# A four-layer graph network on one core: another order of the prologue, low parts of weights on GpSimd, constant matmuls in the last ticks

## The chip, the cores and the metric

The kernel runs on one core of one Trainium2 chip. The metric is the device time of one execution in microseconds (us), lower is better. The engines of the core run their own instruction streams and meet at semaphores: PE (TensorE, matmuls; PEld are its weight loads), DVE (VectorE), ACT (ScalarE), POOL (GpSimd), and SP, whose queue issues the DMAs.

## The reference

There are 32 graphs with 256 nodes and 256 features, each with a 256x256 adjacency. Four layers follow one another, each added to its input and layer-normalised:

```python
x = _layernorm(x + _L0_gnn_ref(x, adj, ...))   # adj * exp(q k^T), normalised by row, times value
x = _layernorm(x + _L1_gnn_ref(x, adj, ...))   # attention by leaky_relu(sj + si); relu(sum_k T^k x Wk[k] + bk[k]), K = 3
x = _layernorm(x + _L2_gnn_ref(x, adj, ...))   # hypergraph convolution, relu, layer norm (gamma, beta), convolution, + x
x = _layernorm(x + _L3_gnn_ref(x, adj, ...))   # relu([x, adj x / deg] W^T)
```

All values are float32. Query, key and value weights, Wk, W1 (256 to 512), W2 (512 to 256), W3 and all bias vectors are inputs.

## The kernel before

**Arithmetic.** A float32 product is made of three matmuls in the type fp32r: each operand is split into a high part (the rounded value) and a low part (the rest), and high x high, high x low and low x high are added in PSUM (`product`, or `high_terms` and `low_terms` where one half of an operand comes late). High parts are made mostly by ACT (`high_part`, L452), low parts by POOL (L349) and DVE (L772). The one-off products of weights use plain float32 matmuls (`plain`, L1095).

**Pipeline.** `walk` runs ticks k = 0, 1, 2, ... on each engine. `run(op, lag)` in a tick does step `op` for graph k - lag, so that a graph passes layer 0 in tick k, layer 1 in k + 1, layer 2 in k + 2 and k + 3, layer 3 in k + 3 and k + 4. In each tick an engine does its steps in the written order of its own `tick` function; that order is all that sets the order of work. There is no planner. Ticks 0 to 3 fill the pipeline; ticks 32 to 36 drain it.

**Steps spoken of.** Layer 0: `v` (value), `t` (query-key product on x), `sT` (scores), `pv`, `z0`, `stats0`, `x1` (normalised output); `gram` is the product of the 0/1 adjacency with its scaled self, which layer 2 uses; it needs `HTb` from ACT, which needs `binv` from DVE. Layer 1: `x1T` (transpose), `y2` (its last two columns are sj and si, read by `scol` on DVE), `siT`, `e1`, `T`, `y10`, `z1`, `z2`. Layer 2: `uT`, `h`, `y`, `ss`, `u2`. Layer 3: `x3T`, `yab`, `ag`.

**Prologue.** SP first issues the loads: xT of graph 0, Wkey, bq, bkey, WvT, Wq, bv, the adjacency and x of graph 0, nine loads for layer 1 (semaphore `ld_layer1`), six for layer 2 (`ld_layer2`: gamma, beta, W2, W1, b1, b2), two for layer 3. Weights are staged in buffers that the pipeline uses later (`st_...`).
PE folds weights before graph 0: Wq and Wkey are multiplied into one matrix (`mm_qk`), the bias vectors into columns and a scalar (`mm_c`, `mm_qk_col`, `mm_bqbk`). DVE splits the results (`split`, L674 to L676). `p_mm` counts PE's results, `p_rep` the operands that DVE repeats or scales, `p_hi` ACT's high parts, `p_done` what DVE has finished.
In tick 0 PE also does `fold_layer1` (after `sT`) and `fold_layer2` (after `pv`, before `gram`). DVE does `layer1_operands`, `layer1_biases`, `layer1_weights` after `t_lo`; `layer1_folded` and `layer2_operands` before `z0`; and `layer2_folded`, `layer2_split`, `layer2_weights`, `layer3_weights` after `stats0`. ACT makes wk_hi, w1_hi and w3_hi (`layer1_high` L461, `layer2_high` L467, `layer3_high` L471).

Of the kernel before, what the change touches and what calls it, by code (L numbers as in the profile page):

```python
# [38 lines left out]
def build_graph_stack(nc, A):  # L39
# [10 lines left out]
    with ctx:  # L50
# [163 lines left out]
        p_done = sem("p_done")  # L214

        st_wq, st_wk = R2[:, 0:2, :], R2[:, 2:4, :]
# [10 lines left out]
        mm_qk, mm_c = bank(3, 0), ps[3][:, 1, 0:DT]  # L229
# [3 lines left out]
        bq_col, bk_col = cols[:, 0:2], cols[:, 2:4]  # L233
# [12 lines left out]
        def _(sp):  # L246
# [13 lines left out]

            load("xT", xT, ld_xT, 0)
            weights(ld_score, (st_wk, tiles(A["Wkey"])), (bq_col, column(A["bq"], DT)), (bk_col, column(A["bkey"], DT)))
            weights(ld_value, (st_vT, tiles(A["WvT"])))
            weights(ld_qk, (st_wq, tiles(A["Wq"])))
# [73 lines left out]
        def _(pool):  # L338
# [17 lines left out]

            def xT_lo(g, at, loaded):
                pool.wait_ge(s["xT_hi"], at())
                low_part(RA0[:, 1], xT[g % 2][:, :, :], RA0[:, 0], "xT_lo")
# [28 lines left out]
            def w1_lo(g, at, loaded):  # L388
# [39 lines left out]
            def tick(run, k):  # L428
# [3 lines left out]
                run(w1_lo, 2)  # L432
# [6 lines left out]
                run(xb, 0)  # L439
                run(u_lo, 2)  # L440
# [9 lines left out]
        def _(act):  # L450
# [168 lines left out]
            def tick(run, k):  # L619
# [17 lines left out]
                if k == 0:  # L637
                    act.wait_ge(p_done, 4)
# [3 lines left out]
                run(y2_hi, 1)  # L642
                run(t_hi, 0)
                if k == 0:
                    layer1_high()
# [4 lines left out]
                if k == 0:  # L650
                    layer2_high()
# [3 lines left out]
                run(pT_hi, 0)  # L655

# [3 lines left out]
        def _(dve):  # L660
# [19 lines left out]
            dve.wait_ge(ld_score, 16 * 3)  # L680
            dve.wait_ge(p_const, 1)
            repeat(rep_bk, bk_col, DT).then_inc(p_rep, 1)
            dve.wait_ge(p_mm, 1)
            step(dve.tensor_copy(v_hi[:, :, D], mm_c))
            dve.tensor_tensor(v_lo[:, :, D], mm_c, v_hi[:, :, D].bitcast(F32), ALU.subtract)
            dve.wait_ge(ld_value, 16)
            split(v_hi[:, :, 0:D], v_lo[:, :, 0:D], st_vT).then_inc(p_done, 1)
            dve.wait_ge(p_mm, 2)
            dve.tensor_copy(qk_col[:, :], mm_qk_col).then_inc(p_done, 1)
            split(qk_hi[:, :, :], qk_lo[:, :, :], mm_qk).then_inc(p_done, 1)  # L690
            dve.wait_ge(p_mm, 3)
            dve.tensor_copy(bqbk[:, :], mm_bqbk).then_inc(p_done, 1)
            for lo_zero in [Y[:, 1, :, D:DY] for Y in (Y0, Y1, Y3)] + [w2_lo[:, :, D:DY]]:
                dve.memset(lo_zero.bitcast(F32), 0.0)
# [4 lines left out]
            for hi_zero in [Y[:, 0, :, D + 1:DY] for Y in (Y0, Y1, Y3)] + [w2_hi[:, :, D + 1:DY]]:  # L699
                dve.memset(hi_zero.bitcast(F32), 0.0)  # L700
            dve.wait_ge(p_done, 4)
# [667 lines left out]
```

## Time and profile before

| what | value |
|---|---|
| median of 3 runs | 989.82 us (986.1, 989.82, 990.14) |
| the profiled execution's own time | 987.89 us |
| its span, first to last instruction | 986.1 us |
| PE busy | 933.9 us, 95% |
| DVE, ACT, POOL busy | 789.4, 686.0, 675.3 us |
| mean granted TensorE clock | 0.980 |

The span is counted from the first instruction; times of rows are from there. The profiled execution's own time is 1.8 us more than its span. The granted clock is 1.00 at 2.4 GHz and 0.50 at 1.2 GHz.

### The profile page before, as it was taken

The page shows a single profiled execution, that of the slowest core. Times are in us where ns is not written, and L with a number is a line of the kernel's source. Part 1 is how long each engine was busy: PE and PEld are TensorE (multiplying, and loading weights), DVE is VectorE, ACT ScalarE, POOL GpSimd, SP SyncE. Part 2 cuts the span into 40 slices and gives each one's busy share as a digit, 9 for nine tenths or more (in the row PEclk, how much of TensorE's full clock was granted, in tenths as well). Part 3 has the DMA queues.
Part 4 walks back from the last instruction along what each step waited for, and adds up shares of the span by engine and source line. Part 5 has one row for each costly group of instructions (what it writes and reads, how often), then busy time and mean ns, then how long its engine had stood idle before and what let it go on. Part 6 is the DMA issues. An engine that isn't in the chain of part 4 may idle for free.

```text
span 986.1 us, 20384 instructions
## 1 busy us (share of the span) xinstructions
PE 933.9 (95%) x6904; PEld 889.7 (90%) x6904; DVE 789.4 (80%) x2973; ACT 686.0 (70%) x1410; POOL 675.3 (68%) x713
## 2 busy tenths in 40 slices
PE   6678999999999999999999999999999999999873
PEld 5568999999999999999999999999999999999872
DVE  3666788888888888888888888888888888888754
ACT  2256678777777777777777777777777777777631
POOL 1245787777777877777778777777787777777641
PEclk9799999999999999999999999999999999999986
DMA  8111212132222112222222212222212123111100
GB/s 250 33 49 60 60 49 49 50 71 67 68 71 60 59 48 51 71 71 65 71 69 51 60 38 71 65 71 71 71 49 66 32 70 88 38 49 38 29 11 22
DMA packets 72408, 59.95 MB, mean 61 GB/s; under 512 B 15600, under 2 KB 71920, under 8 KB 72304
## 3 DMA queue, kind: packets, MB, share of 16 engines
q1 hardware_dynamic: 72304, 58.65, 21.4%
q8 instruction: 55, 0.90, 0.6%
q14 instruction: 49, 0.40, 0.2%
HBM read 50.21 MB, written 8.42 MB: 59 GB/s over the span
## 4 chain that ended last, share of the span: by engine, by line
PE 91%; DVE 5%; ACT 2%; issue 1%; POOL 1%; DMA 0%; SPq 0%; POOLq 0%; DVEq 0%; ACTq 0%
PE ps L1082 46%; PE ps L1089 23%; PE ps L1071 14%; PE ps L1180 3%; PE ps L1173 1%; PE ps L1168 1%; PE ps L1095 1%; PE ps L1269 1%; PE ps L1207 1%; DMA cols<-in_bkey 0%; DVE sm L757 0%; DVE wk_lo L723 0%; ACT X L457 0%; DVE Y L772 0%; ACT RA L452 0%
## 5 line engine op out<-in xcount | busy, mean ns | idle before, releaser
L353 POOL TENSOR_TENSOR sm<-sm,minus_half 128x2 f32<-128x2 f32 x128 | 100.5, 785 | 113.1 <-DVE sm L768 111.6
L1082 PE MATMUL ps<-Y,RB 128*128 128x258 f32 x768 | 111.9, 289 | 9.1 <-DVE Y L772 5.8
L457 ACT ACTIVATE X<-Z,sm 128x256 f32<-128x256 f32 x190 | 103.7, 597 | 17.0 <-DVE Z L1009 10.5
L1082 PEld LDWEIGHTS ps<-Y,RB 128*128 128x128 f32 x768 | 99.4, 192 | 10.3 <-DVE Y L772 6.5
L757 DVE BATCH_NORM_STATS2 sm<-Z 128x6 f32<-128x256 f32 x256 | 95.7, 416 | 2.3
L349 POOL TENSOR_TENSOR RB<-E,RB 128x512 fp32r<-128x512 f32 x64 | 82.9, 1296 | 6.5 <-ACT RB L452 6.3
L1071 PE MATMUL ps<-wk_hi,RA 128*128 128x512 f32 x256 | 85.6, 396 | 0.2 <-DVE Y L772 0.2
L349 POOL TENSOR_TENSOR RL<-R,RH 128x1024 fp32r<-128x1024 f32 (+1 forms) x32 | 75.6, 2361 | 2.3 <-ACT RH L452 2.3
L452 ACT ACTIVATE Y<-ps 128x512 fp32r<-128x512 f32 x96 | 57.5, 599 | 26.2 <-DVE K L898 24.5
L1082 PE MATMUL ps<-RA,RB 128*128 128x256 f32 x512 | 71.6, 282 | 4.3 <-ACT RB L485 3.1
L349 POOL TENSOR_TENSOR RB<-U,RB 128x512 fp32r<-128x512 f32 x32 | 41.6, 1299 | 49.2 <-ACT RB L452 49.2
L772 DVE TENSOR_TENSOR Y<-ps,Y 128x512 fp32r<-128x512 f32 x96 | 65.7, 685 | 10.9 <-ACT Y L452 8.9
L1082 PEld LDWEIGHTS ps<-RA,RB 128*128 128x128 f32 x512 | 67.1, 188 | 8.0 <-ACT RB L485 3.7
L452 ACT ACTIVATE RA<-ps 128x512 fp32r<-128x512 f32 x64 | 38.3, 598 | 47.2 <-PE ps L1180 47.2
L452 ACT ACTIVATE GB<-ps 128x512 fp32r<-128x512 f32 x32 | 19.2, 599 | 67.5 <-PE ps L1173 67.5
L1089 PE MATMUL ps<-Y,RB 128*128 128x258 f32 x384 | 63.3, 288 | 0.4 <-POOL RB L349 0.4
L1082 PE MATMUL ps<-w_lo,RH 128*128 128x258 f32 x256 | 63.4, 284 | 0.0
L1082 PE MATMUL ps<-w_hi,RH 128*128 128x258 f32 x256 | 63.1, 282 | 0.0
L1082 PE MATMUL ps<-RB,w_hi 128*128 128x256 f32 x256 | 61.7, 281 | 1.1 <-DVE Z L978 1.1
L1082 PE MATMUL ps<-RB,w_lo 128*128 128x256 f32 x256 | 61.7, 281 | 0.0
L349 POOL TENSOR_TENSOR RA<-R,RA 128x512 fp32r<-128x512 f32 x32 | 41.6, 1300 | 24.7 <-ACT RA L452 24.7
L1071 PEld LDWEIGHTS ps<-wk_hi,RA 128*128 128x128 f32 x256 | 48.4, 189 | 10.4 <-DVE Y L772 0.4
(197 smaller groups left out, 3235.2 us busy)
## 6 DMA issues: line engine op xcount, KB each, us to landing
A<-in_adjT SPq DMA_DIRECT2D x96, 256.0 KB, 3.4
xT<-in_xT SPq DMA_DIRECT2D x32, 256.0 KB, 2.7
x<-in_x SPq DMA_DIRECT2D x32, 256.0 KB, 3.0
out_x<-O SPq DMA_DIRECT2D x32, 256.0 KB, 2.2
w_bc<-deg_rows SPq DMA_DIRECT2D x32, 128.0 KB, 4.4
st_w<-in_W2T SPq DMA_DIRECT2D x1, 512.0 KB, 6.0
st_w<-in_W1T SPq DMA_DIRECT2D x1, 512.0 KB, 6.0
deg_rows<-sm SPq DMA_DIRECT2D x32, 1.0 KB
```

The lines of the kernel that those rows point to most:

```text
L349: pool.tensor_tensor(lo, full, hi.bitcast(F32), ALU.subtract).then_inc(s[done], 1)
L353: pool.tensor_tensor(rstd(l, g), veps(l, g), minus_half[:, :], ALU.pow).then_inc(s["rs" + l], 1)
L452: act.activation(hi, full, ACT.Copy).then_inc(s[done], 1)
L457: last = act.activation(dst[:, t, :], src[:, t, :], ACT.Identity, bias=nbias(l, g)[:, t:t + 1], scale=rstd(l, g)[:, t:t + 1])
L757: last = dve.bn_stats(stats(l, g, t), src[:, t, :])
L772: dve.tensor_tensor(lo, full, hi.bitcast(F32), ALU.subtract).then_inc(s[done], 1)
L1071: last = pe.matmul(out, lhs(k, a), rhs(k, b), start=(k == 0 and m == 0), stop=(k == kt - 1 and m == 2))
L1082: pe.matmul(out, lhs(i, k, a), rhs(i, k, b), start=(i % per_bank == 0 and k == 0 and m == 0), stop=False)
L1089: last = pe.matmul(out, lhs(i, k, a), rhs(i, k, b), start=False, stop=((i + 1) % per_bank == 0 and k == kt - 1))
L1095: last = pe.matmul(out, lhs(k), rhs(k), start=(k == 0), stop=(k == kt - 1))
L1168: pe.matmul(ps[0][:, i, 0:DY], HT[:, k, tl(i)], HTb[:, 0, k, :], start=(k == 0), stop=False)
L1180: last = pe.transpose(bank(layer, 0)[:, d, tl(j)], X[:, j, tl(d)], ident[:, :])
```

## The change

Prologue, loads: Wkey, Wq, bq are loaded first and counted by `ld_score`, then bkey (`ld_qk`), then xT and WvT. Wkey is staged in E1. Wq is staged with a row pitch of 258 columns, and bq lies in column 256 of it.
Prologue, PE: twelve matmuls of `ones` by `ones` stand before the first wait. The Wq and bq products are one product of 257 columns. The scalar `mm_bqbk` comes before `mm_qk_col`.
DVE: splits the value weights before it waits for PE; makes the high part of qk, then bqbk, then the low part, the memsets, and qk_col last. `layer2_operands` moves up to just after `layer1_biases`, before `binv`; `layer1_folded` moves behind `stats0` and takes the low part of Wk[2] with it; the other two low parts of Wk, `layer2_folded` and the high part of W2 (`layer2_high`) move behind `x1T_lo`. The low parts of W1, W2 and W3 leave DVE.
POOL: `later_weights`, four subtractions in tick 1 after `xb`, makes them.
ACT: wk_hi moves behind `eT`, w1_hi behind `pT_hi`, of tick 0.
PE: `fold_layer2` moves from before `gram` to behind it. In ticks 33, 34 and 35 `busy` multiplies the constants `v_hi` into a PSUM bank that nothing reads any more: 33 matmuls in tick 33, 53 in tick 34 and 10 in tick 35, in nine groups.

```diff
@@ -258,10 +262,10 @@
                     for dst, src in pairs:
                         sp.dma_start(dst, src).then_inc(done, 16)
 
+            weights(ld_score, (st_wk, tiles(A["Wkey"])), (st_wq, tiles(A["Wq"])), (bq_col, column(A["bq"], DT)))
+            weights(ld_qk, (bk_col, column(A["bkey"], DT)))
             load("xT", xT, ld_xT, 0)
-            weights(ld_score, (st_wk, tiles(A["Wkey"])), (bq_col, column(A["bq"], DT)), (bk_col, column(A["bkey"], DT)))
             weights(ld_value, (st_vT, tiles(A["WvT"])))
-            weights(ld_qk, (st_wq, tiles(A["Wq"])))
             weights(ld_bv, (bv_bc[:, :], A["bv"].partition_broadcast(P)))
             load("adjT", A0, ld_A0, 0)
             load("x", x, ld_x, 0)
@@ -354,6 +358,15 @@
                 pool.wait_ge(s["rs" + l], at())
                 pool.tensor_tensor(nbias(l, g), neg_mean(l, g), rstd(l, g), ALU.mult).then_inc(s["nb" + l], 1)
 
+            def later_weights():
+                pool.wait_ge(p_hi, 3)
+                for h in range(2):
+                    pool.tensor_tensor(w3_lo[:, h * DT:(h + 1) * DT, :], st_w3[h],
+                                       w3_hi[:, h * DT:(h + 1) * DT, :].bitcast(F32), ALU.subtract).then_inc(p_low, 1)
+                pool.tensor_tensor(w1_lo[:, :, :], st_w1[:, :, :], w1_hi[:, :, :].bitcast(F32), ALU.subtract).then_inc(p_low, 1)
+                pool.wait_ge(p_done, 6)
+                pool.tensor_tensor(w2_lo[:, :, 0:D], st_w2, w2_hi[:, :, 0:D].bitcast(F32), ALU.subtract).then_inc(p_low, 1)
+
             def xT_lo(g, at, loaded):
                 pool.wait_ge(s["xT_hi"], at())
                 low_part(RA0[:, 1], xT[g % 2][:, :, :], RA0[:, 0], "xT_lo")
@@ -385,7 +398,7 @@
                 pool.wait_ge(s["T_hi"], at())
                 low_part(RB1[:, 1], E1[:, :, :], RB1[:, 0], "T_lo")
 
-            def w1_lo(g, at, loaded):
+            def w1_lo_step(g, at, loaded):
                 pool.wait_ge(s["w1_hi"], at())
                 low_part(RA1[:, 1], R1[:, 0:2, :], RA1[:, 0], "w1_lo")
 
@@ -429,7 +442,7 @@
                 run(xT_lo, 0)
                 run(rs4, 5)
                 run(aT_lo, 4)
-                run(w1_lo, 2)
+                run(w1_lo_step, 2)
                 run(rs0, 1)
                 run(r_lo, 3)
                 run(rs1, 2)
@@ -437,6 +450,8 @@
                 run(x2_lo, 2)
                 run(yf_lo, 3)
                 run(xb, 0)
+                if k == 1:
+                    later_weights()
                 run(u_lo, 2)
                 run(T, 1)
                 run(rs3, 3)
@@ -635,24 +650,26 @@
                 run(x2, 2)
                 run(x2_hi, 2)
                 if k == 0:
-                    act.wait_ge(p_done, 4)
+                    act.wait_ge(p_done, 2)
                 run(v_hi_step, 0)
                 run(yf_hi, 3)
                 run(zs, 1)
                 run(y2_hi, 1)
+                if k == 0:
+                    act.wait_ge(p_done, 4)
                 run(t_hi, 0)
-                if k == 0:
-                    layer1_high()
                 run(u_hi, 2)
                 run(e1, 1)
                 run(aT_hi, 3)
                 run(eT, 0)
                 if k == 0:
-                    layer2_high()
+                    layer1_high()
                 run(T_hi, 1)
                 run(y1_sb, 1)
                 run(x3, 3)
                 run(pT_hi, 0)
+                if k == 0:
+                    layer2_high()
 
             walk(B, tick, 6)
 
@@ -677,19 +694,18 @@
 
             for half in (v_hi, v_lo):
                 dve.memset(half[:, :, D + 1:DY].bitcast(F32), 0.0)
-            dve.wait_ge(ld_score, 16 * 3)
+            dve.wait_ge(ld_qk, 16)
             dve.wait_ge(p_const, 1)
             repeat(rep_bk, bk_col, DT).then_inc(p_rep, 1)
+            dve.wait_ge(ld_value, 16)
+            split(v_hi[:, :, 0:D], v_lo[:, :, 0:D], st_vT)
             dve.wait_ge(p_mm, 1)
             step(dve.tensor_copy(v_hi[:, :, D], mm_c))
-            dve.tensor_tensor(v_lo[:, :, D], mm_c, v_hi[:, :, D].bitcast(F32), ALU.subtract)
-            dve.wait_ge(ld_value, 16)
-            split(v_hi[:, :, 0:D], v_lo[:, :, 0:D], st_vT).then_inc(p_done, 1)
+            dve.tensor_tensor(v_lo[:, :, D], mm_c, v_hi[:, :, D].bitcast(F32), ALU.subtract).then_inc(p_done, 1)
+            step(dve.tensor_copy(qk_hi[:, :, :], mm_qk))
             dve.wait_ge(p_mm, 2)
-            dve.tensor_copy(qk_col[:, :], mm_qk_col).then_inc(p_done, 1)
-            split(qk_hi[:, :, :], qk_lo[:, :, :], mm_qk).then_inc(p_done, 1)
-            dve.wait_ge(p_mm, 3)
             dve.tensor_copy(bqbk[:, :], mm_bqbk).then_inc(p_done, 1)
+            dve.tensor_tensor(qk_lo[:, :, :], mm_qk, qk_hi[:, :, :].bitcast(F32), ALU.subtract).then_inc(p_done, 1)
             for lo_zero in [Y[:, 1, :, D:DY] for Y in (Y0, Y1, Y3)] + [w2_lo[:, :, D:DY]]:
                 dve.memset(lo_zero.bitcast(F32), 0.0)
             for edge in [HTb[:, a, :, N + 1:DY] for a in range(2)]:
@@ -698,6 +714,8 @@
                 dve.memset(hi_one.bitcast(F32), 1.0)
             for hi_zero in [Y[:, 0, :, D + 1:DY] for Y in (Y0, Y1, Y3)] + [w2_hi[:, :, D + 1:DY]]:
                 dve.memset(hi_zero.bitcast(F32), 0.0)
+            dve.wait_ge(p_mm, 3)
+            dve.tensor_copy(qk_col[:, :], mm_qk_col).then_inc(p_done, 1)
             dve.wait_ge(p_done, 4)
 
             def layer1_operands():
@@ -713,13 +731,14 @@
                 dve.wait_ge(p_mm, 4)
                 dve.tensor_tensor(e_const[:, :], mm_const, ab_col, ALU.add)
                 step(dve.tensor_copy(wk_hi[:, :, K - 1, D:DY], mm_s))
-                dve.tensor_tensor(wk_lo[:, :, K - 1, D:DY], mm_s, wk_hi[:, :, K - 1, D:DY].bitcast(F32),
+                dve.tensor_tensor(wk_lo[:, :, K - 1, D:DY], mm_s, wk_hi[:, :, K - 1, D:DY].bitcast(F32), ALU.subtract)
+                dve.wait_ge(p_hi, 1)
+                dve.tensor_tensor(wk_lo[:, :, K - 1, 0:D], st_kw[K - 1], wk_hi[:, :, K - 1, 0:D].bitcast(F32),
                                   ALU.subtract).then_inc(p_done, 1)
                 dve.wait_ge(p_done, 5)
 
             def layer1_weights():
-                dve.wait_ge(p_hi, 1)
-                for k in range(K):
+                for k in range(K - 1):
                     dve.tensor_tensor(wk_lo[:, :, k, 0:D], st_kw[k], wk_hi[:, :, k, 0:D].bitcast(F32), ALU.subtract)
 
             def layer2_operands():
@@ -728,11 +747,6 @@
                 for k in range(HT_):
                     last = dve.tensor_scalar(gam_w2[:, k, :], st_w2[:, k, :], gam_col[:, k:k + 1], None, ALU.mult)
                 last.then_inc(p_rep, 1)
-
-            def layer2_weights():
-                dve.wait_ge(p_hi, 2)
-                dve.tensor_tensor(w1_lo[:, :, :], st_w1[:, :, :], w1_hi[:, :, :].bitcast(F32), ALU.subtract)\
-                    .then_inc(p_done, 1)
 
             def layer2_folded():
                 dve.wait_ge(p_mm, 5)
@@ -742,15 +756,8 @@
                                                     ALU.mult, ALU.add)
                 step(last)
 
-            def layer2_split():
-                split(w2_hi[:, :, 0:D], w2_lo[:, :, 0:D], st_w2)
-
-            def layer3_weights():
-                dve.wait_ge(p_hi, 3)
-                for h in range(2):
-                    last = dve.tensor_tensor(w3_lo[:, h * DT:(h + 1) * DT, :], st_w3[h],
-                                             w3_hi[:, h * DT:(h + 1) * DT, :].bitcast(F32), ALU.subtract)
-                last.then_inc(p_done, 1)
+            def layer2_high():
+                dve.tensor_copy(w2_hi[:, :, 0:D], st_w2).then_inc(p_done, 1)
 
             def layer_norm_stats(src, l, g, at):
                 for t in range(NT):
@@ -1026,7 +1033,7 @@
                 if k == 0:
                     layer1_operands()
                     layer1_biases()
-                    layer1_weights()
+                    layer2_operands()
                 run(z3, 3)
                 run(stats3, 3)
                 run(z4, 4)
@@ -1037,16 +1044,10 @@
                 run(other_hidden, 2)
                 run(x3T_lo, 3)
                 run(w1, 1)
-                if k == 0:
-                    layer1_folded()
-                    layer2_operands()
                 run(z0, 0)
                 run(stats0, 0)
                 if k == 0:
-                    layer2_folded()
-                    layer2_split()
-                    layer2_weights()
-                    layer3_weights()
+                    layer1_folded()
                 run(sqs, 2)
                 run(other_hidden_lo, 2)
                 run(h1, 1)
@@ -1056,6 +1057,10 @@
                 run(x2b, 2)
                 run(other_x2, 1)
                 run(x1T_lo, 0)
+                if k == 0:
+                    layer1_weights()
+                    layer2_folded()
+                    layer2_high()
                 run(hstat, 2)
                 run(yb_lo, 3)
                 run(scol, 0)
@@ -1096,18 +1101,21 @@
                 return last
 
 
+            pe.wait_ge(p_const, 1)
+            for _ in range(12):
+                pe.matmul(ps[3][:, 1, 0:P], ones[:, :], ones[:, :], start=True, stop=True)
+
             pe.wait_ge(ld_score, 16 * 3)
             for d in range(DT):
-                last = plain(mm_c[:, d:d + 1], lambda k: st_wk[:, k, tl(d)], lambda k: bq_col[:, k:k + 1], DT)
+                last = plain(mm_qkc[:, d, :], lambda k: st_wk[:, k, tl(d)], lambda k: st_wqb[:, k, 0:D + 1], DT)
             last.then_inc(p_mm, 1)
             pe.wait_ge(ld_qk, 16)
-            for d in range(DT):
-                plain(mm_qk[:, d], lambda k: st_wk[:, k, tl(d)], lambda k: st_wq[:, k, :], DT)
+            pe.wait_ge(p_rep, 1)
+            plain(mm_bqbk, lambda k: rep_bk[:, k, :], lambda k: bq_col[:, k:k + 1], DT).then_inc(p_mm, 1)
+
             for d in range(DT):
                 last = plain(mm_qk_col[:, d:d + 1], lambda k: st_wq[:, k, tl(d)], lambda k: bk_col[:, k:k + 1], DT)
             last.then_inc(p_mm, 1)
-            pe.wait_ge(p_rep, 1)
-            plain(mm_bqbk, lambda k: rep_bk[:, k, :], lambda k: bq_col[:, k:k + 1], DT).then_inc(p_mm, 1)
 
             def fold_layer1():
                 pe.wait_ge(p_rep, 2)
@@ -1118,9 +1126,14 @@
 
             def fold_layer2():
                 pe.wait_ge(p_rep, 3)
+                pe.wait_ge(p_done, 5)
                 pe.wait_ge(ld_layer2, 16 * 6)
                 plain(mm_w2b, lambda k: rep_bet[:, k, :], lambda k: st_w2[:, k, :], HT_)
                 plain(mm_w2_sum, lambda k: ones[:, :], lambda k: gam_w2[:, k, :], HT_).then_inc(p_mm, 1)
+
+            def busy(out, count):
+                for _ in range(count):
+                    pe.matmul(out, v_hi[:, 0, 0:P], v_hi[:, 0, 0:D], start=True, stop=True)
 
             pe.wait_ge(p_const, 3)
 
@@ -1310,30 +1323,48 @@
                 if k == 1:
                     pe.wait_ge(p_done, 5)
                 run(y2, 1)
+                if k == 34:
+                    busy(bank(0, 1)[:, 0], 6)
+                if k == 35:
+                    busy(bank(0, 1)[:, 0], 10)
                 run(ag, 4)
                 run(siT, 1)
                 run(uT, 2)
                 if k == 0:
                     pe.wait_ge(p_done, 3)
                 run(t, 0)
+                if k == 34:
+                    busy(bank(0, 1)[:, 0], 8)
                 run(u2, 3)
                 run(sT, 0)
                 if k == 0:
                     fold_layer1()
+                if k == 1:
+                    pe.wait_ge(p_done, 6)
                 run(y10, 1)
                 if k == 2:
-                    pe.wait_ge(p_done, 6)
+                    pe.wait_ge(p_low, 4)
+                if k == 33:
+                    busy(bank(0, 1)[:, 0], 7)
                 run(h, 2)
+                if k == 33:
+                    busy(bank(0, 1)[:, 0], 11)
+                if k == 34:
+                    busy(bank(0, 1)[:, 0], 34)
                 run(x3T, 3)
                 run(z1, 1)
                 run(pv, 0)
-                if k == 0:
-                    fold_layer2()
-                if k == 3:
-                    pe.wait_ge(p_done, 7)
+                if k == 33:
+                    busy(bank(0, 1)[:, 0], 4)
+                if k == 34:
+                    busy(bank(0, 1)[:, 0], 5)
                 run(yab, 3)
                 run(z2, 1)
                 run(gram, 0)
+                if k == 0:
+                    fold_layer2()
+                if k == 33:
+                    busy(bank(0, 1)[:, 0], 11)
                 run(y, 2)
                 run(x1T, 0)
                 run(ss, 2)
```

## Rows read from the trace of the kernel before

**Rows 1.** The page: busy us, share and instructions; one costly group.
```profile
PE 933.9 (95%) x6904; PEld 889.7 (90%) x6904; DVE 789.4 (80%) x2973; ACT 686.0 (70%) x1410; POOL 675.3 (68%) x713
...
L349 POOL TENSOR_TENSOR RL<-R,RH 128x1024 fp32r<-128x1024 f32 (+1 forms) x32 | 75.6, 2361 | 2.3 <-ACT RH L452 2.3
```

**Rows 2.** Chain of waits, steady part: start us, us, what.
```profile
105.60 2.80 PE ps L1071 x12
133.71 2.80 PE ps L1071 x12
```

**Rows 3.** Chain of waits, fill.
```profile
6.18 7.84 PE ps L1095 x28
...
18.60 1.66 PE ps L1071 x12
...
30.57 5.61 PE ps L1095 x16
...
43.44 2.06 PE ps L1082 x8
...
48.73 0.21 DVE sm L882
```

**Rows 4.** Busy time by window, PE: window, length, busy, granted clock, DMA share, GB/s.
```profile
30.00:31.00 1.00, 0.43 (x1) 0.50 0.74 249
...
971.00:972.00 1.00, 1.00 (x4) 0.50 0.50 177
```

**Rows 5.** DMA issues (KB each, us from issue to landing), and one issue in time.
```profile
b_bc<-in_b SPq DMA_DIRECT2D x1, 128.0 KB, 5.7
R<-in_Wq SPq DMA_DIRECT2D x1, 256.0 KB, 4.2
cols<-in_bq SPq DMA_DIRECT2D x1, 1.0 KB, 3.5
...
15.24 0.51 SPq L259 DMA_DIRECT2D b_bc<-in_b  x1
```

**Rows 6.** Timeline of the fill: start us, us, what [idle before, releaser].
```profile
24.06 1.75 DVE L723 TENSOR_TENSOR wk_lo<-YF,wk_hi 128x512 fp32r<-128x512 f32 x1
25.74 0.68 DVE L723 TENSOR_TENSOR wk_lo<-Z,wk_hi 128x512 fp32r<-128x512 f32 x1
26.34 0.20 DVE L843 TENSOR_SCALAR sm<-sm 128x1 f32<-128x1 f32 x2
27.44 0.15 DVE L714 TENSOR_TENSOR e_const<-ps,cols 128x1 f32<-128x1 f32 x1
27.61 1.23 PE L1089 MATMUL ps<-Y,RB 128*128 128x258 f32 x4 [0.41 <-POOL RB L349]
30.43 0.16 DVE L818 RECIPROCAL sm<-ps 128x2 f32<-128x2 f32 x1
32.85 0.20 DVE L768 TENSOR_SCALAR sm<-sm 128x1 f32<-128x1 f32 x2
37.98 0.69 DVE L675 CAST w_hi<-st_w 128x1024 fp32r<-128x1024 f32 x1
53.44 1.29 POOL L382 TENSOR_TENSOR E<-E,A 128x512 f32<-128x512 f32 x1 [18.12 <-ACT E L542]
```

**Rows 7.** Timeline of the drain, PE.
```profile
925.35 0.40 PE L1082 MATMUL ps<-w_hi,RA 128*128 128x512 f32 x1
928.11 1.11 PE L1082 MATMUL ps<-RA,RB 128*128 128x256 f32 x8
947.43 0.66 PE L1180 MATMUL ps<-ident,X 128*128 128x128 f32 x4 [1.51 <-ACT X L457]
967.14 1.11 PE L1180 MATMUL ps<-ident,X 128*128 128x128 f32 x4 [5.06 <-ACT X L457]
968.94 0.79 PE L1082 MATMUL ps<-w_hi,RA 128*128 128x512 f32 x1 [0.69 <-ACT RA L452]
975.77 1.53 PE L1082 MATMUL ps<-Y,RB 128*128 128x258 f32 x8 [1.90 <-DVE Y L772]
```

More of the change, by code:

```diff
@@ L214, in build_graph_stack @@
         p_done = sem("p_done")
-        st_wq, st_wk = R2[:, 0:2, :], R2[:, 2:4, :]
+        p_low = sem("p_low")
+        st_wk = E1[:, :, :]
+        st_wqb = R2[:, :, :].rearrange("p t n -> p (t n)")[:, 0:DT * DY].rearrange("p (k n) -> p k n", n=DY)
+        st_wq, bq_col = st_wqb[:, :, 0:D], st_wqb[:, :, D]
         gam_w2 = R2
@@ L227, in build_graph_stack @@
         rep_bet = R3[:, :, :].rearrange("p t (a n) -> p (t a) n", a=2)
-        mm_qk, mm_c = bank(3, 0), ps[3][:, 1, 0:DT]
+        mm_qkc = ps[3][:, :, 0:D + 1]
+        mm_qk, mm_c = mm_qkc[:, :, 0:D], mm_qkc[:, :, D]
         mm_s = ps[2][:, 1, 0:2 * DT].rearrange("p (t c) -> p t c", t=DT)
@@ L232, in build_graph_stack @@
         mm_w2b, mm_w2_sum = bank(2, 0)[:, 1], bank(3, 1)[:, 1]
-        bq_col, bk_col = cols[:, 0:2], cols[:, 2:4]
+        bk_col = cols[:, 2:4]
         awj_col, awi_col = cols[:, 4:6], cols[:, 6:8]
```

## The prediction

> **What bounds the kernel now.** I read the busy table first: TensorE (PE) is busy 95% of the span, VectorE 80%, the others 70% or less [rows 1]. An average over a fill, a steady part and a drain says little about a change that touches only fill and drain, so the chain of waits came next. In the steady part the same piece, the twelve 512-column matmuls of one graph's y10, returns 28.11 us later (133.71 - 105.60), and every piece between is PE [rows 2]. That period is PE's own work. The diff leaves the steady ticks alone: four low parts move, and every busy() is tied to a tick from 33 on. So the gain has to come from before about 80 us or after about 930 us.
>
> The fill's chain [rows 3] has two places that are no steady work. (a) Fold matmuls in float32 from 6.18 for 7.84 us, after which v of graph 0 starts; its t starts at 18.60. (b) A second fold of 5.61 us from 30.57, and then, from 36.18, VectorE alone with weight work (W2's fold and cast, and four groups of low parts); only then v of graph 1 at 43.44, and the columns sj and si of graph 0 at 48.73. From there tick 1 is a normal tick. The time of that 48.73 event is what the fill is worth: whatever it gains, all later ticks gain.
>
> In the drain PE waits for others: 1.51 us before one transpose, 5.06 before the last, 1.90 before the last aggregation [rows 7]. After such waits the granted clock is at its lower level, 0.50, which is 1.2 GHz against 2.4 [rows 4].
>
> **The change, part by part: the fill.**
>
> Front. The DMA that PE needs first is now the third issued; bq stood third too and landed 3.5 us after issue at 1.74 (slots on SP's queue are 0.5 us apart), so 5.2 instead of 6.18 [rows 3, 5]. The twelve constant matmuls before it (24 half-records of 128 columns) take, by the 5.61 us that sixteen of 256 columns took with the clock half low and half high, about 24 x 0.175 = 4.2 us from about 1.05, to 5.3: they end as the load lands. Bounds: all low, 5.3 us (to 6.4); all high, 3 us, which the load hides. c is now the 257th column of the qk product: 20 half-records remain of 28. At the low clock that is 7.84 less 1.8 = 6 us, at the high one about 3.5. v needs xT and WvT too, now fifth and sixth in the queue: 3.27 + 4.2 (the sixth slot's time to landing, that of Wq before) = 7.5 [rows 5], then VectorE's cast and subtraction, then c's column: about 9.3. PE is done with its folds at 8.9 (high) to 12.7 (low, with constants to 6.4). I take v at 9.3 to 10 and t at about 13.3 against 18.60 [rows 3], 5 us earlier.
>
> The DVE queue then meets a new wait. layer2_operands stands before binv and z0, and waits for all six layer-2 loads. The last, b2 spread over the partitions, is issued at 15.24 and lands 5.7 us on, at 20.94 [rows 5]; SP's queue ahead of it holds the same DMAs in another order. VectorE, done with t_lo and layer 1's biases near 18, waits about 3 us. Queued behind: binv, z0, stats0, layer1_folded, and through them HTb, x1, gram. So most of the front's 5 us is swallowed here, and it is needed only so that pv of graph 0 is ready near 24.6 (before it ended at 28.84, t's start plus 10.2 [rows 3, 6], so about 23.5 now). From 20.94 the sum is:
> - layer2_operands and layer1_folded's three small operations together: 30.43 - 27.44 = 2.99; binv 27.44 - 26.34 = 1.10; z0 and stats0 32.85 + 0.20 - 30.43 = 2.62; one wk_lo, which moved in before p_done 5, 0.68 [rows 6]. Sum 7.39, to 28.3.
> - The second fold waits for that p_done 5, and stands behind gram now, not ahead of it: 5.61 (all high 4.1, all low 7.1) [rows 3, 4], to 33.9.
> - x1's transpose and its evacuation: 1.80 at the low clock less 0.45 = 1.35 [rows 7]; x1T_lo 0.68, two wk_lo 1.36; then the folded W2 and its cast, 37.98 + 0.69 - 36.18 = 2.49 [rows 3, 6]; semaphores about 0.2. Sum 6.1, to 40.1.
> Beside it PE does v(1) and y2(0), 5.3 us when low (48.73 - 43.44) [rows 3], from about 34.7 to 40.0 at worst: just covered. So sj and si come at 40.1 instead of 48.7: **8.6 us**. Without the b2 wait it would be 2.8 more.
>
> GpSimd's four subtractions: two of 1.3 us, and two of 1024 columns at 2.36 [rows 1], 7.3 us on GpSimd's queue in tick 1. The first three need p_hi 3 (near 30.4) and end near 35.4; w2_lo waits for p_done 6, 40.1 to 42.5. Behind them wait T(0), pT(1), and the rest. T(0) needs e1; T began at 53.44 before, 4.7 us after the 48.73 event [rows 3, 6], so 44.8 now. Cost nothing, with 2.4 us of cover; if e1 were ready at once it would cost 2.4. VectorE's saved w2, w1 and w3 low parts are already out of the sum above.
>
> One row bears on where they stand: a 512-column subtraction on VectorE took 1.75 us where its twin took 0.68, while GpSimd worked on its own tensors [rows 6]. By the Trainium skill (SBUF — State Buffer, section "SBUF: two separate sides") a VectorE operation with two SBUF inputs and a GpSimd operation take a shared port pair as a lock for the whole instruction; the trace agrees with this one, 1.07 us. By it the v_lo split beside xT_lo would lose up to 1 us, swallowed by the b2 wait, and wk_lo at 36 would meet w1_lo only if that slipped by 1 us.
>
> **The drain.** A busy() matmul has 256 columns. yab, twelve of 512, takes 928.11 - 925.35 = 2.76 us at the high clock, so 0.115 each; at the low, yab took 975.77 - 968.94 - 1.90 = 4.93, so 0.205 each [rows 7]. There are 96: 11.0 us or 19.7. At the high clock they fit the waits they stand in: 11 = 1.27 in 1.51, 34 = 3.9 in 5.06, 10 = 1.15 in 1.90 [rows 7]. What they give if the clock stays up:
> - yab(30), low before: about 1.6 us earlier, but then eleven constants (1.27) stand between it and y(31): 0.3 left. The eight before u2(31) delay only its first half; the second waits for GpSimd anyway.
> - last transpose 1.11 - 0.66 = 0.45; last yab 4.93 - 2.76 = 2.17; the last aggregation, twelve of 258 columns, is half a yab, 2.48 against 1.39, of which I take 1.0 since its start was still high [rows 7].
> Sum 3.9; I take **3.7**, since a part may stay low.
> The bounds here: the clock does not hold and the constants run at 0.205: the groups overrun their waits by about 0.5, 0.8, 0.2, 1.0, 1.0, 1.9, 0.4 and 0.2, about 6 us lost; or it holds everywhere and the y(31) part gains a further 1.
>
> The Trainium skill (TensorE: Matmul & The Clock Gate, section "HAM oscillation — how this bites in real kernels") has it that idle stretches make the array fall to half rate again and that filling them avoids it; the rows above agree. The same page (section "What's actually happening") says that the moment of the change moves from run to run. That speaks against counting every stretch, and would make the gain differ by a us or two between executions.
>
> **Sum.** 8.6 + 3.7 = 12.3. The profiled execution took 987.89 (span 986.1, 1.8 around it): 975.6. The three timed runs were 986.1, 989.82 and 990.14; the profiled one lies 1.9 below their median, so I put the median of the new kernel 0.9 higher, at **976.5**.
>
> **The rivals.**
> 1. The constants don't pay: the clock falls despite them, or they stand in the way. For it: PE's waits there are long and the eleven before y(31) have no wait of their own. Against: every group but those is shorter than its wait. Drain 0 to -6 instead of +3.7: 980 to 986, 981 taken. Chance 0.15.
> 2. The fill gives less: PE stays at the low clock through the front (v at 12.7, t 3 us later than taken, past the b2 cover) or the whole second fold is low (1.5). For it: before, PE was fully busy from 6.18 and the matmuls of the front were still at the low spacing. Fill 4 to 5.5: 980. Chance 0.13.
> 3. More: layer 2's loads don't hold VectorE, since the queue drains sooner with other targets, or the low-clock stretch in tick 1's tail goes as well: 2 to 3 more, 972.5. Chance 0.07.
> 4. Slower than before. The steady part is only at 28.11 because the other engines run ahead of PE. If the shorter fill leaves GpSimd (w2_lo till 42.5) or VectorE short of that lead, ticks keep gaps like those PE still had between 84 and 99, 2.2 us in one tick. The price is 2.2 a tick; it decides from the sixth such tick: six make 13.2, 988.8, ten 997.6. Against: VectorE has 15% and GpSimd 25% of a tick free, so the lead builds in one or two ticks. Chance 0.03.
> 5. It doesn't do what it says: SP's order gives no earlier landing and warm matmuls change nothing; then only the weight work's move counts, with the b2 wait in front of it: fill 6, drain 0, 983. Chance 0.04.
>
> The forecast keeps 0.58. **Range 970.5 to 984**: the second fold (+-1.5), tick 1's clock (+1.7 if the wait for VectorE lets it fall, -2.2 if the low stretch there goes), the drain (-1 to +5). A measurement of this kernel can tell about 0.5%, 4.9 us: faster below 984.9. Of rival 1 its upper end and of rival 4 half lies above. Faster 0.91, same 0.07, slower 0.02.
>
> **What would show it.** v of graph 0 near 9.5 and t near 13.3. VectorE idle before rep_bet till near 21, released by b2's DMA. Second fold from 28.3, sj and si at 40.1. GpSimd's w2_lo just after that, e1 later than its end. Period 28.11. From graph 31's y on, granted clock 1.00 through both last yab, the last one 2.8 us long. Wrong if sj and si come later than 43, if PE waits for GpSimd's T in tick 1, or if a group of constants ends after what it waits beside.

## The result and the profile after

The changed kernel takes 977.24 us (median of 4 runs, 974.07 to 980.26) against 989.54 before (4 runs). The ratio of the runs is 0.9891, 95% interval 0.9864 to 0.9919: 8 to 13.5 us faster, 10.8 by the ratio. Forecast: 976.5, with 970.5 to 984 as range. A second set on one chip gave 978.1 against 987.4, ratio 0.991 (0.9894 to 0.9926), so nearer 9 us than 12. One reason for the 12.3 between the first medians is the sample of the kernel before: three of its four runs took 989.3 to 990.1, while of its 46 runs in the later sets only nine took 989 or more.

The profiled execution is the slowest of the four (980.26, span 978.4), 7.7 us under the span before. First the fill. The chain of waits of the changed kernel (start us, us, what), which answers to [rows 3]:

```profile
1.06 4.51 PE ps L1106 x24
5.58 2.97 PE ps L1100 x20
...
10.09 1.21 PE ps L1087 x8
...
13.92 2.92 PE ps L1076 x12
...
30.04 4.50 PE ps L1100 x16
...
36.34 2.06 DVE wk_lo L742 x2
...
40.70 0.15 DVE sm L888
...
48.43 3.01 PE ps L1076 x12
...
99.89 2.80 PE ps L1076 x12
```

v starts at 10.1, t at 13.9, the second fold at 30.0, and sj and si come at 40.7 to 40.9, where [rows 3] has 48.7. That is 7.9 us between these two profiles; how far one profile of the kernel before can be trusted there is taken up under the drain's constants on it. In steady state y10 stands at 99.89 against 105.60 [rows 2], only 5.7 earlier: tick 1, from sj to y10 of the next graph, lost 2.2 us. The granted clock and the matmuls show where. Windows of the changed kernel, PE alone (window, length, busy, granted clock, DMA share, GB/s):

```profile
12.00:14.00 2.00, 0.20 (x2) 0.50 1.03 325
...
42.00:44.00 2.00, 2.00 (x11) 0.50 0.13 47
```

It was low from about 42 to 49, after PE had waited from 37.8 for VectorE; before, that stretch of the tick ran high. t and sT of graph 1 took 2.82 and 2.93 us here, 1.67 and 1.70 in a second profile of the same kernel, where the clock stayed at 1.00. The steady part kept its period: y10 of graph 31 is at 912.07, and 99.89 to 912.07 is the same 812.2 us as 105.60 to 917.75 before.

The drain, chain of waits of the changed kernel; it answers to [rows 7]:

```profile
912.07 3.06 PE ps L1076 x12
...
930.39 2.09 PE ps L1087 x8
932.48 0.86 PE ps L1094 x4
933.34 1.71 PE ps L1087 x8
...
944.41 2.11 PE ps L1087 x8
946.52 0.92 PE ps L1094 x4
947.45 1.31 PE ps L1136 x11
...
962.53 0.67 PE ps L1193 x4
...
963.87 2.11 PE ps L1087 x8
965.98 0.93 PE ps L1094 x4
...
968.80 1.24 PE ps L1087 x8
970.03 0.49 PE ps L1094 x4
```

Read it against [rows 7]: the last transpose is at the high clock (0.67 for 1.11), so are the last yab, 3.04 us (963.87 to 966.91), and the last aggregation, 1.73; L1136 are the constants. The eleven before y(31) are on the chain by themselves, for 1.31 us. From the last y10 matmul on, the execution took 63.7 us against 65.7, so 2.0 us came from the drain. Of the ticks before, ag(29) and uT(31) were still low, 930 to 936: no constants stand there.

### The profile page after: what moved, and what is told of

It is laid out like the page before. It is cut to its first block, busy times and chain, and to the rows that moved or that the text cites. A ratio compares the mean times of both kernels' runs of the same rounds, so it can differ in the third digit from the quotient of the medians.

```text
span 978.4 us, 20611 instructions
## 1 busy us (share of the span) xinstructions
PE 943.4 (96%) x7016; PEld 901.8 (92%) x7016; DVE 786.8 (80%) x2969; ACT 685.9 (70%) x1410; POOL 682.1 (70%) x717
## 3 DMA queue, kind: packets, MB, share of 16 engines
q1 hardware_dynamic: 72304, 58.65, 21.9%
## 4 chain that ended last, share of the span: by engine, by line
PE 92%; DVE 4%; ACT 2%; issue 1%; POOL 1%; POOLq 0%; DVEq 0%; ACTq 0%
PE ps L1087 46%; PE ps L1094 23%; PE ps L1076 14%; PE ps L1193 3%; PE ps L1186 2%; PE ps L1181 2%; PE ps L1282 1%; PE ps L1100 1%; PE ps L1220 1%; PE ps L1106 0%; DVE Y L779 0%; DVE sm L764 0%; ACT RA L467 0%; ACT X L472 0%; POOL sm L357 0%
## 5 line engine op out<-in xcount | busy, mean ns | idle before, releaser
L467 ACT ACTIVATE Y<-ps 128x512 fp32r<-128x512 f32 x96 | 57.5, 599 | 26.2 <-DVE K L905 24.5
L779 DVE TENSOR_TENSOR Y<-ps,Y 128x512 fp32r<-128x512 f32 x96 | 65.7, 684 | 7.7 <-ACT Y L467 5.6
```

The source lines that it names most:

```text
L467: act.activation(hi, full, ACT.Copy).then_inc(s[done], 1)
L779: dve.tensor_tensor(lo, full, hi.bitcast(F32), ALU.subtract).then_inc(s[done], 1)
```

## The experiments

Each kernel has 5 to 12 runs; those of one letter (`a`, `b`, `c`) shared a chip and the runs of the kernel before. Ratios are to the kernel before; 0.001 is 1 us. Intervals are about +-0.002, so a difference between two changed kernels below about 3 us is not shown by the times alone. For such differences the table has two times from one profiled execution of each kernel: that of sj of graph 0 (scol) and the tail, from the start of the last y10 matmul to the end. Both vary between executions of the same kernel: five profiles with the changed fill as it is have scol at 40.0 to 40.7, and the tail with the change's constants alone is 62.7 to 63.7.

| kernel | ratio (95%) | median us | scol us | tail us |
|---|---|---|---|---|
| before | 1 | 989.5, 987.4, 987.0, 987.7 | 48.7 | 65.7 |
| a_changed | 0.991 (0.9894 to 0.9926) | 978.1 | 40.5 | 62.7 |
| a_no_drain_constants | 0.9919 (0.9903 to 0.9936) | 979.2 | 40.6 | 64.5 |
| a_drain_constants_only | 0.9972 (0.9958 to 0.9986) | 983.4 | 45.2 | 63.9 |
| a_no_first_constants | 0.9908 (0.9888 to 0.9929) | 977.3 | 39.1 | 62.7 |
| b_loads_split | 0.9891 (0.9869 to 0.9914) | 976.2 | 40.7 | 63.7 |
| b_low_parts_on_vector | 0.9952 (0.9934 to 0.9969) | 982.5 | 43.2 | 63.7 |
| b_fold_before_gram | 0.9971 (0.9957 to 0.9985) | 984.5 | 44.9 | 63.7 |
| b_fill_constants | 0.9893 (0.9872 to 0.9914) | 976.7 | 38.7 | 63.6 |
| c_constants_before_ag | 0.9888 (0.9867 to 0.9909) | 976.6 | 40.5 | 61.1 |
| c_no_constants_before_last_y | 0.9875 (0.9852 to 0.9897) | 975.3 | 40.0 | 61.5 |
| c_all | 0.9848 (0.9826 to 0.987) | 972.7 | 38.6 | 61.1 |
| c_all_no_first | 0.9888 (0.9865 to 0.9912) | 977.0 | 38.9 | 61.1 |

**The changed kernel again.**

> The changed kernel itself, run on the chip of the others of this call as their yardstick. Both theories: 12 us (9 to 14) under the kernel before, granted clock by execution between 0.98 and 0.99, and the time of an execution falling as its clock rises.

It was 9 us faster than the kernel before, the lower end of the expected. z0 of graph 0 has two arms: b2's load, through layer2_operands and binv on VectorE, and t, sT and pv on PE. In this profile the other arm than in the first one held it. The chain of waits of this execution:

```profile
15.87 6.05 DMA b_bc<-in_b
22.01 1.92 DVE R L688 x4
...
26.20 0.89 DVE Z L830 x2
...
29.66 5.57 PE ps L1100 x16
```

Here b2's spread landed at 21.9 and held layer2_operands, binv and z0, as the forecast had it; in the first profile it landed at 20.6, and pv, with t and sT at the low clock, was last:

```profile
20.71 0.87 DVE L688 TENSOR_SCALAR R<-ones,cols 128x128 f32<-128x128 f32 x4 [0.67 <-DMA b_bc<-in_b]
...
26.38 0.17 DVE L825 RECIPROCAL sm<-ps 128x2 f32<-128x2 f32 x1 [1.63 <-PE ps L1094]
```

z0 came at 26.0 and 26.4: the two arms are within half a microsecond. About 1 us of the first arm is the four operations of L688, 1.92 us here and 0.87 in the other profile. The expected order of time and clock held for this kernel: of its ten executions in the two sets those at 0.980 took 979.3 and 980.3 us, the one at 0.990 took 974.1. It does not hold for every kernel: within a_drain_constants_only the executions at 0.992 took 985.8 to 986.8, those at 0.985 to 0.988 took 982.1 to 984.8.

**Without the drain's constants.**

```diff
-                for _ in range(count):
+                for _ in range(0):
```

> The changed kernel without the 96 constant matmuls of ticks 33 to 35, the prologue as changed. Theory: the drain's constants give 3.7 us, so 3.7 us (2 to 5) slower than the changed kernel, 8.6 us under the one before; the last yab at the low clock, 4.9 us for its 12 matmuls. Rival (the constants don't pay): within 1 us of the changed kernel.

Slower by 1.1 us in the median, within the intervals, so the times decide neither for the theory nor for the rival; the tail is 0.8 to 1.8 longer. This kernel has the fill alone: 8.0 us under the kernel before (6.3 to 9.6), against 8.6 forecast. The chain of its last matmuls, last yab and last aggregation:

```profile
959.71 3.68 PE ps L1087 x8
963.38 0.94 PE ps L1094 x4
...
966.22 1.83 PE ps L1087 x8
968.05 0.87 PE ps L1094 x4
```

4.6 and 2.7 us against 3.0 and 1.7: with the transpose (1.13 against 0.67) the constants give 3.0 us there, of 3.6 forecast. But its yab(30) and y(31) ran high without any constant (granted clock 1.00 from 935 to 955), so the 1.6 us of the forecast were not there to be had in this execution, and the eleven constants before y(31) cost their time. The last yab was forecast at 4.9.

**The drain's constants on the kernel before.**

```diff
+                if k == 34:
+                    busy(bank(0, 1)[:, 0], 6)   # and the eight other groups, where the change has them
```

> The kernel before with the 96 constants of ticks 33 to 35 and nothing else of the change. Theory: 3.7 us (2 to 5) faster than before, so that fill and drain add up. Rival: within 1 us of before, all of the gain is the fill's.

Ratio 0.9972, 2.8 us (1.4 to 4.2): the lower part of the expected, and the rival falls. The two measurements bracket the drain's share: 1 to 3 us.

This profile shows a second thing. Its fill is that of the kernel before, yet scol is at 45.2 and not at 48.7. Its chain, against [rows 3]:

```profile
5.78 6.31 PE ps L1095 x28
12.09 1.06 PE ps L1082 x8
...
15.43 1.65 PE ps L1071 x12
```

The matmuls of the fold's last part and of v run at the high spacing here, at the low one in [rows 3]; t starts 3.2 us earlier. So one and the same prologue gives scol at 45.2 or 48.7, and the 7.9 us between the first two profiles would be 4.5 against this one. (Its tail, 63.9 against 65.7, is 1.8 us shorter.) The size of the fill is therefore taken from the runs without the drain's constants, 8.0 us.

**Without the first twelve constants.**

```diff
-            for _ in range(12):
+            for _ in range(0):
```

> The changed kernel without the twelve constant matmuls of its first 5 us. Theory after the trace of the changed kernel: pv of graph 0 ended last before z0 (26.3 us), not the b2 load (20.6), so whatever the front loses arrives at z0 one for one: its fold then runs at the low clock, v starts 2 to 3 us later, and the kernel is 2 to 3 us slower. Rival, the forecast's own: the wait for b2 covers it, under 1 us slower.

No difference: 977.3 against 978.1, so the rival holds and the theory falls. Rows of this kernel's PE timeline, the fold, v, sT and the start of gram:

```profile
5.17 3.45 PE L1100 MATMUL ps<-R,E 128*128 128x257 f32 x8 [5.17 <-DMA R<-in_bq]
...
10.04 0.28 PE L1087 MATMUL ps<-v_hi,RA 128*128 128x258 f32 x1
...
15.82 1.22 PE L1087 MATMUL ps<-RA,RB 128*128 128x256 f32 x8 [0.99 <-ACT RB L500]
16.88 0.64 PE L1094 MATMUL ps<-RA,RB 128*128 128x256 f32 x4
...
25.81 1.23 PE L1181 MATMUL ps<-HTb,HT 128*128 128x258 f32 x4 [2.70 <-ACT HTb L526]
```

The fold is slow (3.45 us against 1.90), but v is high by 10.0, and sT takes 1.5 us. With the constants the fold is fast and v starts no sooner (10.09 in the first profile, 9.36 in the second, 9.71 here), for in the first profile v waits for VectorE's split, and in the second the twelve constants run on till 6.3, 1 us past the load. In those two profiles t took 2.9 and 2.8 us at the low clock. It is not shown that the constants cause this: the same twelve, with the same waits behind them, stand in eight kernels whose profiles are kept, and t ran low in five and high in three (b_low_parts_on_vector, b_fold_before_gram, c_no_constants_before_last_y). Rows of the last of these, the first and last pieces of t:

```profile
13.17 0.47 PE L1076 MATMUL ps<-RA,qk_hi 128*128 128x256 f32 x2 [1.79 <-DVE Y L779]
...
14.54 0.27 PE L1076 MATMUL ps<-RA,qk_lo 128*128 128x256 f32 x1
```

Without the constants z0 stood at 24.6, 1.4 us sooner than in a_changed: b2 landed at 21.6 and the L688 operations took 0.87. gram then waited for a third thing: xT of graph 1 landed at 24.3, and ACT makes its high part before HTb. The profiled execution is the fastest of its six (974.5), so its scol of 39.1 says little about the median.

**Split loads.**

```diff
-                    (st_w2, tiles(A["W2T"])), (st_w1[:, :, :], tiles(A["W1T"])),
-                    (b1_col[:, :], ...), (b2_bc[:, :], ...))
-            weights(ld_layer3, (st_w3[0], ...
+                    (st_w2, tiles(A["W2T"])))
+            weights(ld_layer3, (st_w1[:, :, :], tiles(A["W1T"])), (b1_col[:, :], ...), (b2_bc[:, :], ...), (st_w3[0], ...
```

> The changed kernel with W1, b1 and b2 counted with layer 3's loads and issued after W2, so that VectorE's layer2_operands waits for gamma, beta and W2 alone. Forecast's mechanism (the b2 wait holds z0): z0 of graph 0 up to 2.8 us earlier and the kernel as much faster. Rival (pv is late by itself at the low clock, z0 at 26.0 in either case): under 1 us. The profiles so far show one execution with each end: expected 0.5 to 1.5 us faster than the changed kernel.

Ratio 0.9891, 1.9 us under a_changed's, inside the intervals. In its profile z0 is at 26.39 all the same, held by PE at the low clock (VectorE was idle for 3.73 us before it): taking one arm away leaves the other. This profile fell on the slowest of the six (980.36); the five others took 974.9 to 976.5, and what they gained is not seen in a profile.

**Low parts on VectorE.**

```diff
-                if k == 1:
-                    later_weights()                      # GpSimd
+                step(dve.tensor_copy(w2_hi[:, :, 0:D], st_w2))
+                ...                                      # four subtractions on VectorE, before scol(0)
```

> The changed kernel with the four late low parts back on VectorE, behind the high part of W2 and before scol of graph 0 (2.46 us for W2 and W1, 1.3 for W3). Theory: scol is VectorE-bound, so 3 to 3.8 us slower than the changed kernel, less up to 0.9 where wk_lo stood against GpSimd's w1_lo. Rival: the wait for y2 covers it, under 1 us.

4.2 us slower than a_changed by ratio, scol 43.2, so 2.6 later. The move to GpSimd is worth about this. It isn't free: rows of the changed kernel, GpSimd's w1_lo, w2_lo and T, and VectorE's two wk_lo:

```profile
34.84 2.41 POOL L366 TENSOR_TENSOR w_lo<-st_w,w_hi 128x1024 fp32r<-128x1024 f32 x1
40.86 2.19 POOL L368 TENSOR_TENSOR w_lo<-st_w,w_hi 128x1024 fp32r<-128x1024 f32 x1 [3.62 <-DVE w_hi L760]
46.31 1.28 POOL L395 TENSOR_TENSOR E<-E,A 128x512 f32<-128x512 f32 x1 [3.26 <-ACT E L557]
...
36.26 1.54 DVE L742 TENSOR_TENSOR wk_lo<-U,wk_hi 128x512 fp32r<-128x512 f32 x1
37.72 0.68 DVE L742 TENSOR_TENSOR wk_lo<-YF,wk_hi 128x512 fp32r<-128x512 f32 x1
```

The first wk_lo took 1.54 us where the second took 0.68; w1_lo ran to 37.25. T (the third row) waited 3.26 us for ACT after w2_lo had ended, so GpSimd's queue held nothing up.

**The fold before gram.**

```diff
+                if k == 0:
+                    fold_layer2()
                 run(gram, 0)
-                if k == 0:
-                    fold_layer2()
```

> The changed kernel with the second fold of PE before gram of graph 0, as it was before. Theory: fold still starts at 29.7 for it waits for layer1_folded, and gram and all that follows it come behind, x1T about 1.5 us later: 1.5 us slower than the changed kernel. Rival: PE's order is free since VectorE is late anyway, under 0.5 us.

6 us slower than a_changed, not 1.5; scol 44.9, 4.3 late. Its chain of waits:

```profile
29.15 5.85 PE ps L1100 x16
35.00 0.48 PE ps L1181 x4
...
35.99 0.60 ACT GB L467
36.58 0.98 ACT X L472 x2
37.56 1.04 ACT w_hi L489 x2
38.60 0.49 ACT RA L467
...
39.81 2.40 DVE wk_lo L742 x2
...
44.90 0.15 DVE sm L888
```

This is one line of work up to sj (44.90). With gram first, ACT does G_hi (the high part of gram's result, GB), x1 and the high parts of W3 while PE folds for 5 us: from 29.70 to 32.3 in the first profile. With the fold first, all three stand one after another on the chain, since ACT's queue has x1 and w3_hi behind G_hi, and GpSimd's low parts slide onto VectorE's two (2.40 us). This swap and the move to GpSimd are the two largest parts of the fill that were tested; 6 and 4.2 us are more than the fill's 8, so they overlap and don't add up. Of the 6 us 4.3 are there at scol; where the rest arises is open.

**Constants in the waits of the fill.**

```diff
+                    busy(bank(3, 0)[:, 0], 14)   # before t; 6 ones before v, 6 before sT, 9 before pv, 7 before gram, 18 before siT
```

> The changed kernel with constants in PE's waits of ticks 0 and 1 as well: 6 float32 ones before v, then 14 before t, 6 before sT, 9 before pv, 7 before gram, and 18 before siT of graph 0. Theory: the clock stays at its upper level from v to the end of tick 1; t, sT and the second fold at the high clock give 1.3, 1.0 and 1.3 us, and tick 1 loses no 2 us in the executions in which it did: 2 to 4 us faster than the changed kernel, and less spread between executions. Rival: they stand in the way, 0 to 2 us slower.

z0 at 24.4, the second fold 3.7 us, scol at 38.7, 2 us earlier; the clock stayed high to 40, then fell in tick 1 after all, so that y10 of graph 2 is at 97.9. The 18 constants before siT ended at 37.25 and left PE idle for 1.9 us more; with c_all's 32 it was 0.6, and the clock did not fall. Ratio 0.9893, 1.7 us under a_changed's, in the direction expected and not beyond the intervals.

**The drain's gaps and all together.**

> The changed kernel with 19 more constants in tick 33, before ag of graph 29, where PE waits 2.5 us and the clock then falls (930 to 937 in three of the profiles). Theory: 19 x 0.115 = 2.2 us fit the wait, the low stretch goes or shrinks, 1 to 2 us faster than the changed kernel. Rival: the clock falls in another place instead or the constants overrun, within 0.5 us.

```diff
+                if k == 33:
+                    busy(bank(0, 1)[:, 0], 19)   # before ag(29)
```

0.9888, 2.2 us under a_changed's, inside the intervals; the clock is at 1.00 from 920 to 970, the tail 61.1 us, 1.6 to 2.6 shorter, as expected.

> The changed kernel without the 11 constants of tick 33 that stand before y of graph 31. The forecast says that they take 1.3 us of a gain of 1.6: without them y starts up to 1 us earlier and the kernel is 0.5 to 1 us faster, if the clock stays up. Rival: they hold the clock for the ticks behind, and without them it is 0 to 2 us slower.

Those eleven left out: 0.9875, 3.5 us under a_changed's, with intervals that still touch; tail 61.5 us, 1.2 to 2.2 shorter. y(31) started right behind yab (944.6), and the clock stayed at 1.00 from 935 to 970. In this profile the clock didn't need them, and by the first chain of the drain they cost about 1.3 us.

> The changed kernel with the split loads, the 19 constants before ag and constants in PE's waits of ticks 0 and 1: 6 of ones before v, 14 before t, 6 after each of the first two t, 9 before pv, 16 before gram, 32 before the first siT, 11 before the first z1, 13 before the second x1T. Theory (a falling clock is what is left in fill and drain): scol near 37, no low stretch between 35 and 65 or 925 and 940, 970 to 973 us, 5 to 7 under the changed kernel. Rival: constants overrun their waits and gains don't add up, 975 to 977.

0.9848, 972.7 us, runs between 971.85 and 973.43: better than both kernels, 4 to 6 us under the changed one, and the smallest spread of all. scol is later than expected, 38.6 for 37: z0 came at 24.1, but HTb, and with it gram, waited for xT of graph 1 (24.5), and GpSimd's w1_lo (32.79 to 35.19) costs the first wk_lo more since VectorE arrives earlier. Chain of waits of c_all:

```profile
27.70 3.69 PE ps L1100 x16
...
33.19 3.14 DVE wk_lo L742 x2
...
38.64 0.15 DVE sm L888
```

> The same without the twelve constant matmuls ahead of the first load. Since v's fold then runs at the low clock but t and sT were at the high one in the profile without them (z0 24.6 against 26.0 to 26.4), one theory has it 0 to 1.5 us faster than with them; the other, that with constants in all later waits the clock no longer falls before t, has it 1 to 2 us slower.

977.0, 4 us slower than with them, and its runs spread from 972.7 to 979.7 at granted clocks of 0.995 to 0.999. The profiled one, 972.7, is its fastest and looks like c_all's. So the first constants gained 4 us where the waits behind them are filled too, and nothing measurable where they are not. Where its longer executions lose their 4 to 7 us stays open; no profile fell on one.

## Why the prediction was right

**The fill, 8.6 us forecast.** The runs without the drain's constants give 8.0 us (6.3 to 9.6). scol was forecast at 40.1; the five profiles with the changed fill have 40.0 to 40.7. That the sum from b2's landing held within 0.6 is in part luck, for its steps did not. The second fold was to start at 28.3 and started at 30.0 and 29.7, since z0 came 1.8 and 1.4 us later than the sum's 24.6: once pv was last, once b2 landed 1 us late and L688 took 1 us more. Against that, in the first profile the fold took 4.5 instead of 5.6; in the second it took 5.57, but the steps from its end to scol took 5.3 instead of 6.1. The errors cancelled. The step "t at about 13.3" was right (13.9), but t's own speed wasn't in these two: I had only looked at when the clock rises, not at its fall behind the first waits. So the cover of pv, which I put at 1.1 us, was gone.

**fold behind gram.** The forecast has no price for this swap, and the expectation for its experiment, 1.5 us, took it as a move of PE's alone. It is worth 6 us (b_fold_before_gram), for what ACT does under the fold. The sum came out because it let x1's transpose follow the fold at once, which needs ACT to be done by then; with gram first it is, but that was not argued.

**GpSimd.** Its low parts cost nothing on its own queue, as said; the lock with VectorE, which I had needing a slip of 1 us, struck in the first profile, where the three early low parts began 2 us later than I took (32.4 for 30.4). It cost 0.9 us there, nothing in the second (1.20 us for both wk_lo, which began after w1_lo had ended), and 1.9 in c_all (3.14). The Trainium skill's rule (SBUF — State Buffer, "SBUF: two separate sides") agrees with these rows.

**The drain, 3.7 us forecast.** This is the term that was mis-sized: 1.1 (without) to 2.8 us (alone), 2.0 by the tails of the first two profiles. The last transpose, yab and aggregation gave 3.0, where I had 3.6. Against it stand the eleven constants before y(31), 1.3 us: I credited them with a low yab(30) that is not low in every execution. The sum should have been 3.0 less 1.3. That a filled wait keeps the clock up, which no row of the kernel before could show, is borne out: the granted clock was 1.00 from 940 to 970 in the first profile, where a_no_drain_constants has 0.63 to 0.69 from 955 to 970, and in c_all it was 1.00 from 8 to 965.

**Tick 1.** The range had +1.7 for a clock that falls while PE waits for scol. It cost 2.2 in the first profile; in the second the way from scol to y10 of graph 2 was 1 us shorter than before (40.5 to 96.4, against 48.7 to 105.6). These 3.3 us are most of the 4.5 between the two profiled executions; 1.0 is in the tail.

**The size in all.** 12.3 forecast, 12.3 by the first medians, 10.8 by their ratio, 9 by the second set. The agreement of the first medians is luck within 3 us: three of the four runs of the kernel before took longer than most of its later ones, the drain gave less, and tick 1 took up to 2.2 back. What was right is which pieces leave the fill's chain, and the fill's size within 0.6 us. Rival 4 (slower) had no sign, the period is unchanged.

## What to carry to other kernels

Before a one-off piece is moved along one engine's queue, list what the other engines do while it runs: the same 5 us of PE work hid ACT's work on one side of gram and exposed it on the other, 6 us apart. Constant matmuls paid here in front of work that would else have run at the low clock, inside a wait longer than they are; the eleven in front of work that was ready cost their full 1.3 us. A first warm-up was worth nothing with the next waits left empty (977.3 us without, 978.1 with) and 4 us with them filled (977.0 and 972.7); filling all waits of the fill and the drain gave 4 to 6 us more and the steadiest time. Before a fill is sized from two profiles, look at a second profile of the same prologue: the one before had scol at 48.7 in one and at 45.2 in the other.

## What the runs showed of the hardware

- In the first profile of the changed kernel PE was busy from 1.06 to 8.55, waited till 10.09, and the granted clock fell from 1.00 to 0.50 at about 11.2, while v ran; t and sT then took 2.9 us each. In the second it fell at about 13.0, after a wait from 11.1 to 12.85. In three other profiles with the same constants and waits t took 1.6 us, at the high spacing.
- The granted clock reads 1.00 at the front also where the matmuls have the low spacing: in the kernel before, those of v stand 0.21 us apart at 14 to 15.7 and 0.12 us in a_drain_constants_only at 12 to 13, both under a clock of 1.00. So the mean clock of an execution leaves out what the front lost.
- The same program with the same inputs takes the low clock in other places: the low stretch in tick 1 was there in one profile of the changed kernel (42 to 49) and absent in the other; the one in the drain covered 930 to 936 in the first, while the second shows 0.78 over 925 to 930 and 0.88 over 930 to 935.
- A VectorE subtraction of two SBUF operands beside a GpSimd one took 1.54 us for 0.68, and two of them 3.14 for 1.20.
- The landing of b2's 128 KB moved between 20.0 and 22.4 us, with the same queue.
